# Layer 1 experts of a two-layer mixture kernel: tiles of two 256-slot pieces with one expert each, 53 tiles for 56

**Profile.** How to read it: one execution, slowest core, us unless ns; L and a number is a source line. 1 busy time by engine, 2 the same in 40 slices (tenths; PEclk the granted TensorE clock), 3 DMA queues, 4 the chain that set the end, 5 groups by cost and what they waited for, 6 DMA issues and landing times.

```text
span 1581.0 us, 27347 instructions
## 1 busy us (share of the span) xinstructions
PE 973.6 (62%) x6672; PEld 603.1 (38%) x6673; DVE 965.2 (61%) x1717; ACT 720.3 (46%) x1165; POOL 1080.8 (68%) x1045
## 2 busy tenths in 40 slices
PE   6685333120076767772674542249999999999955
PEld 1243232120043334431353331145555555555535
DVE  5666756640054444442545654527989999999955
ACT  2231212130065555550222221267878888888840
POOL 5000677777657777776276777774888888888884
PEclk9898555555576555555787775559999999999988
DMA  4000000221122222223200003511222222222209
GB/s 91 4 0 0 21 26 24 49 69 30 29 63 68 63 64 64 63 56 92 72 24 22 25 26 66 122 46 33 58 54 51 58 55 55 58 57 57 59 17 244
DMA packets 178204, 84.42 MB, mean 53 GB/s; under 512 B 110671, under 2 KB 162956, under 8 KB 178157
## 3 DMA queue, kind: packets, MB, share of 16 engines
q1 hardware_dynamic: 150972, 57.43, 15.7%
q0 software_dynamic: 26944, 25.97, 5.3%
q10 hardware_dynamic: 240, 0.44, 0.1%
HBM read 30.07 MB, written 33.33 MB: 40 GB/s over the span
## 4 chain that ended last, share of the span: by engine, by line
POOL 43%; issue 30%; PE 11%; DVE 7%; DMA 4%; SPq 3%; POOLq 1%; ACT 1%; DVEq 0%; ACTq 0%
POOL rows_ffn L588 23%; POOL y_ffn L611 17%; PE bank L760 4%; POOL A L341 3%; DMA y_ffn<-A,DIS 2%; SPq L522 1%; PE bank L1082 1%; DMA B<-y_ffn 1%; PE bank L687 1%; PE bank L693 1%; PE bank L701 1%; PE bank L796 1%; SPq L486 1%; PE bank L814 0%; SPq L472 0%
## 5 line engine op out<-in xcount | busy, mean ns | idle before, releaser
L588 POOL DMA_INDIRECT rows_ffn<-ROWS,IDX x392 | 402.2, 1026 | 296.2 <-DVE IDX L1695 175.2
L611 POOL DMA_INDIRECT y_ffn<-A,DIS x450 | 485.5, 1079 | 136.6 <-issue 102.3
L923 PE MATMUL bank<-RINS,WSTK 128*128 128x512 f16 x1232 | 303.8, 382 | 29.3 <-DMA IDS<-rows_ffn 14.8
L1295 ACT ACTIVATE B<-bank,SCL 128x1024 f32<-128x1024 f32 x168 | 187.3, 1115 | 81.5 <-PE bank L923 81.4
L943 PE MATMUL bank<-FB,A 128*128 128x128 f16 (+1 forms) x2464 | 167.7, 221 | 17.9 <-POOL A L341 17.9
L943 PEld LDWEIGHTS bank<-FB,A 128*128 128x128 f16 (+1 forms) x2464 | 149.6, 99 | 70.0 <-POOL A L341 36.4
L1301 ACT ACTIVATE A<-B 128x1024 f16<-128x1024 f32 x168 | 175.9, 1047 | 0.8 <-DVE B L1895 0.8
L923 PEld LDWEIGHTS bank<-RINS,WSTK 128*128 x1232 | 114.4, 98 | 147.8 <-issue 61.0
L341 DVE TENSOR_TENSOR A<-B,A 128x512 f16<-128x512 f32 x168 | 166.5, 991 | 3.5
L1889 DVE SCALAR_TENSOR_TENSOR B<-bank,SCL,B 128x1024 f32<-128x1024 f32 x112 | 143.8, 1284 | 38.2 <-ACT B L1295 25.2
L341 POOL TENSOR_TENSOR A<-B,A 128x512 f16<-128x512 f32 x112 | 132.6, 1184 | 28.0 <-DVE A L341 26.7
(11 more groups left out here) (255 smaller groups left out, 1560.4 us busy)
## 6 DMA issues: line engine op xcount, KB each, us to landing
FB<-RES SPq DMA_DIRECT2D x56, 192.0 KB
RINS<-rows_ffn SPq DMA_DIRECT2D x113, 65.0 KB
y_ffn<-A,DIS POOLq DMA_INDIRECT x450, 2.2
rows_ffn<-ROWS,IDX POOLq DMA_INDIRECT x392, 2.2
A<-y_ffn SPq DMA_DIRECT2D x10, 512.0 KB, 7.4
B<-y_ffn SPq DMA_DIRECT2D x10, 512.0 KB, 7.3
FB<-RES SPq DMA_DIRECT2D x113, 33.5 KB
X<-in_x SPq DMA_DIRECT2D x8, 392.0 KB, 9.4
```

Source lines behind the costliest of these rows:

```text
L588: pool.indirect_dma_start(scr[t], bass.IndirectOffsetOnAxis(ap=IDX[:, k, n:n + 1], axis=0), ROWS[:, n, :], None).then_inc(sem(f"{t}_dispat ...
L611: pool.indirect_dma_start(ybuf[t], bass.IndirectOffsetOnAxis(ap=DI[t][v][:, q:q + 1], axis=0), YG[t][v][:, q, :], None, bounds_check=TOPK ...
L923: m = pe.matmul(duo[up_place(v, p, w)][:, h * l.S:(h + 1) * l.S], WSTK[:, bass.ds(e * l.stk + (2 * n + part) * P, P)], XSW[v], start=(part ...
L1295: act.activation(SILW[b], duo[up_place(v, p, 0)], ACT.Silu, scale=SCL[:, 11:12]).then_inc(sem("silu"), 1)
```

**Starting point.**

| | before |
|---|---|
| median of 3 runs | 1580.45 us (1574.91 to 1583.52) |
| the profiled execution | 1582.78 us, span 1581.0 us |
| mean granted TensorE clock over the span | 0.735 |
| busy over the span | PE 973.6, DVE 965.2, ACT 720.3, POOL 1080.8 us |
| from 1300 to 1400 us | PE 93.8, DVE 91.7, ACT 82.4, POOL 88.2 us, clock 1.00 |

**Task.**

```python
flat = x.reshape(-1, C)
logits = flat @ router_w.T
probs = jax.nn.softmax(logits, axis=-1)
topk_probs, topk_idx = jax.lax.top_k(probs, TOP_K)          # TOP_K = 2, 8 experts
topk_probs = topk_probs / (jnp.sum(topk_probs, axis=-1, keepdims=True) + 1e-09)
...
h1 = jnp.einsum('nc,ehc->neh', flat, w1)                    # H = 682, C = 64
h3 = jnp.einsum('nc,ehc->neh', flat, w3)
h = jax.nn.silu(h1) * h3
y = jnp.einsum('neh,ech->nec', h, w2)
out = jnp.einsum('ne,nec->nc', gates, y)
```

**Modification.** Layer 1 gets `subs = 2`. Its tile stays 512 slots wide for the engines' elementwise work, but it is made of two pieces of 256 slots; each piece has a place and an expert of its own. The count of tiles is now ceil(((25,088 + 8 x 255) // 256) / 2) = 53 (105 pieces are needed at most, and 106 are provided). Per tile SyncE issues two transposing loads, two of row numbers and two of weights (into twice as many weight buffers), TensorE makes the hidden rows in 44 matmuls of 256 columns with two expert registers, and the down-projection takes its weights from the piece's buffer. The tables have 106 entries in place of 56, the zero padding behind each expert is 256 rows. Layer 0 keeps one piece per tile. The scatters, ScalarE's and VectorE's work per tile are as before.

```diff
 class WideLayer(Layer):
+    subs = 2
...
-        self.tiles = (TOKENS * TOPK + experts * (slots - 1)) // slots
+        self.sub = slots // self.subs
+        self.tiles = -(-((TOKENS * TOPK + experts * (self.sub - 1)) // self.sub) // self.subs)
+        self.pieces = self.tiles * self.subs
...
-        RB = {l.tag: [FB[:, v * l.res:(v + 1) * l.res] for v in range(l.ring)] for l in LAYERS}
+        RB = {l.tag: [FB[:, v * l.res:(v + 1) * l.res] for v in range(l.ring * l.subs)] for l in LAYERS}
...
-            n = 32 if l is L0 else 48
+            n = 32 if l is L0 else 48 * l.subs
...
                 def find(i):
-                    return sp.value_load(ROT[0:1, bass.ds(i, 1)], min_val=0, max_val=l.E * l.cap_tiles - 1)
+                    return [sp.value_load(ROT[0:1, bass.ds(l.subs * i + u, 1)], min_val=0, max_val=l.E * l.cap_tiles - 1)
+                            for u in range(l.subs)]
...
+                def load_rows(places, v):
+                    for u, place in enumerate(places):
+                        if l is L1:
+                            at = XSW[v][:, u * l.sub:(u + 1) * l.sub]
+                            n = l.sub // P
+                            sp.dma_start_transpose(at.rearrange("p (o s) -> p o s", o=1),
+                                                   tokens_v[bass.ds(place * l.sub, l.sub), 0:2 * C])\
+                                .then_inc(sem(f"{t}_loaded{v}"), 16)
+                            sp.dma_start(IDS[:, v * l.QS + u * n:v * l.QS + (u + 1) * n],
+                                         ids_v[bass.ds(place, 1), :, :, C:C + 1].rearrange("i p q w -> (i p) (q w)"),
+                                         allow_slow_non_contiguous=True).then_inc(sem(f"{t}_loaded{v}"), 16)
...
+                def load_weights(places, v):
+                    for u, place in enumerate(places):
+                        sp.dma_start(RB[t][v * l.subs + u], RES[:, bass.ds((place // l.cap_tiles) * l.res, l.res)])\
+                            .then_inc(sem(f"{t}_loaded{v}"), 16)
...
                     for h, n in enumerate(chunks(p, w)):
-                        for part in range(2):
-                            m = pe.matmul(duo[up_place(v, p, w)][:, h * l.S:(h + 1) * l.S],
-                                          WSTK[:, bass.ds(e * l.stk + (2 * n + part) * P, P)],
-                                          XSW[v], start=(part == 0), stop=(part == 1))
+                        for u in range(l.subs):
+                            mine = slice(u * l.sub, (u + 1) * l.sub)
+                            for part in range(2):
+                                m = pe.matmul(duo[up_place(v, p, w)][:, h * l.S:(h + 1) * l.S][:, mine],
+                                              WSTK[:, bass.ds(e[u] * l.stk + (2 * n + part) * P, P)],
+                                              XSW[v][:, mine], start=(part == 0), stop=(part == 1))
                     m.then_inc(sem(f"up{w}"), 1)
...
-                        w = RB[t][v][0:r, k * C:(k + 1) * C].bitcast(F16)
                         for q in range(l.QS):
+                            w = RB[t][v * l.subs + q * P // l.sub][0:r, k * C:(k + 1) * C].bitcast(F16)
...
                 def expert(i):
-                    return pe.value_load(EOT[0:1, bass.ds(i, 1)], min_val=0, max_val=l.E - 1)
+                    return [pe.value_load(EOT[0:1, bass.ds(l.subs * i + u, 1)], min_val=0, max_val=l.E - 1) for u in range(l.subs)]
...
-                ends = end.rearrange("p (o e) -> p o e", o=1).to_broadcast([P, l.tiles, E])
+                ends = end.rearrange("p (o e) -> p o e", o=1).to_broadcast([P, l.pieces, E])
```

More of the change, by code:

```diff
@@ L36 @@
 class Layer:
+    subs = 1
     def __init__(self, tag, experts, hidden, slots, ring, chunk_rows, prep_experts, lag, pool_lows, eps_gate):
@@ L44, in __init__ @@
         self.K = len(self.sizes)
-        self.tiles = (TOKENS * TOPK + experts * (slots - 1)) // slots
+        self.sub = slots // self.subs
+        self.tiles = -(-((TOKENS * TOPK + experts * (self.sub - 1)) // self.sub) // self.subs)
+        self.pieces = self.tiles * self.subs
         self.turns = self.tiles // ring
-        self.cap_tiles = -(-TOKENS // slots) + 2
-        self.cap = self.cap_tiles * slots
+        self.cap_tiles = -(-TOKENS // self.sub) + 2
+        self.cap = self.cap_tiles * self.sub
         self.rows = experts * self.cap
@@ L133, in program @@
         HALF2 = sb("HALF2", [P, HALVES])
-        TILEF = sb("TILEF", [P, max(l.tiles for l in LAYERS)])
+        TILEF = sb("TILEF", [P, max(l.pieces for l in LAYERS)])
         ROUTE = sb("ROUTE", [P, TOPK, NTOK], I32)
@@ L144, in program @@
         EXPI = sb("EXPI", [P, EMAX], I32)
-        EOT = sb("EOT", [P, max(l.tiles for l in LAYERS)], I32)
-        ROT = sb("ROT", [P, max(l.tiles for l in LAYERS)], I32)
+        EOT = sb("EOT", [P, max(l.pieces for l in LAYERS)], I32)
+        ROT = sb("ROT", [P, max(l.pieces for l in LAYERS)], I32)
         ZROW = sb("ZROW", [P, EMAX], I32)
@@ L457, in _ @@
                 sp.wait_ge(sem("consts_ready"), 1)
-                zeros = ZEROS[:, 0:l.QS * WORDS]
+                zeros = ZEROS[:, 0:l.sub // P * WORDS]
                 for e in range(l.E):
                     row = sp.value_load(ZROW[0:1, e:e + 1], min_val=e * l.cap, max_val=e * l.cap + TOKENS)
-                    sp.dma_start(scr[t][bass.ds(row, l.S), :].rearrange("(p q) w -> p (q w)", p=P), zeros)\
+                    sp.dma_start(scr[t][bass.ds(row, l.sub), :].rearrange("(p q) w -> p (q w)", p=P), zeros)\
                         .then_inc(sem(t + "_padded"), 16)
-                sp.dma_start(scr[t][l.rows - l.S:l.rows, :].rearrange("(p q) w -> p (q w)", p=P), zeros)\
+                sp.dma_start(scr[t][l.rows - l.sub:l.rows, :].rearrange("(p q) w -> p (q w)", p=P), zeros)\
                     .then_inc(sem(t + "_padded"), 16)
@@ L468, in _ @@
                 tokens_v = scr[t].bitcast(F16)
-                ids_v = scr[t].rearrange("(i q p) w -> i p q w", p=P, q=l.QS)
+                ids_v = scr[t].rearrange("(i q p) w -> i p q w", p=P, q=l.sub // P)
                 def find(i):
-                    return sp.value_load(ROT[0:1, bass.ds(i, 1)], min_val=0, max_val=l.E * l.cap_tiles - 1)
[L474 to L483, removed]
@@ L485, in load_weights @@
-                def load_weights(place, v):
-                    sp.dma_start(RB[t][v], RES[:, bass.ds((place // l.cap_tiles) * l.res, l.res)])\
-                        .then_inc(sem(f"{t}_loaded{v}"), 16)
+                    return [sp.value_load(ROT[0:1, bass.ds(l.subs * i + u, 1)], min_val=0, max_val=l.E * l.cap_tiles - 1)
[11 more added lines that the diff above has]
+                                         allow_slow_non_contiguous=True).then_inc(sem(f"{t}_loaded{v}"), 16)
+                        else:
+                            sp.dma_start(RIN[t][v], rows_v[bass.ds(place, 1), :, :, :].rearrange("i p q w -> (i p) q w"))\
+                                .then_inc(sem(f"{t}_loaded{v}"), 16)
@@ L1726, in route @@
                 link(dve.tensor_tensor(til, CARRY[:, 1, 0:E], CARRY[:, 0, 0:E], ALU.subtract))
-                link(dve.tensor_scalar(EXPI[:, 0:E], til, float(l.S - 1), None, ALU.add))
-                link(dve.tensor_scalar(EXPI[:, 0:E], EXPI[:, 0:E], l.S.bit_length() - 1, None, ALU.logical_shift_right))
+                link(dve.tensor_scalar(EXPI[:, 0:E], til, float(l.sub - 1), None, ALU.add))
+                link(dve.tensor_scalar(EXPI[:, 0:E], EXPI[:, 0:E], l.sub.bit_length() - 1, None, ALU.logical_shift_right))
                 link(dve.tensor_copy(til, EXPI[:, 0:E]))
@@ L1731, in route @@
                 link(dve.tensor_tensor_scan(end, one, til, 0.0, ALU.mult, ALU.add))
-                ends = end.rearrange("p (o e) -> p o e", o=1).to_broadcast([P, l.tiles, E])
-                cmp_ = A[:, 0:E * l.tiles].rearrange("p (i e) -> p i e", e=E)
-                own, start = (A[:, EMAX * l.tiles + k * l.tiles:EMAX * l.tiles + (k + 1) * l.tiles] for k in range(2))
-                link(dve.tensor_tensor(cmp_, ends, TILEF[:, 0:l.tiles].rearrange("p (i o) -> p i o", o=1).to_broadcast([P, l.tiles, E]),
+                ends = end.rearrange("p (o e) -> p o e", o=1).to_broadcast([P, l.pieces, E])
+                cmp_ = A[:, 0:E * l.pieces].rearrange("p (i e) -> p i e", e=E)
+                own, start = (A[:, EMAX * l.pieces + k * l.pieces:EMAX * l.pieces + (k + 1) * l.pieces] for k in range(2))
+                link(dve.tensor_tensor(cmp_, ends, TILEF[:, 0:l.pieces].rearrange("p (i o) -> p i o", o=1).to_broadcast([P, l.pieces, E]),
                                        ALU.is_le))
@@ L1740, in route @@
                 link(dve.tensor_reduce(start, cmp_, AX.X, ALU.max))
-                link(dve.tensor_scalar(EOT[:, 0:l.tiles], own, float(E - 1), None, ALU.min))
-                link(dve.tensor_tensor(start, TILEF[:, 0:l.tiles], start, ALU.subtract))
```

(4 more changed lines are left out.)

**After the run.** About level: a run takes 0.43% less time than it did.

The changed kernel takes 1572.73 us (median of 8 runs, 1569.47 to 1574.71) against 1579.3 us beside it. The ratio is 0.9957, with a 95% interval of 0.9939 to 0.9975: faster by 6.8 us (3.9 to 9.6), where 20 us were forecast. The profiled execution has a span of 1571.4 us, at a mean granted clock of 0.736.

What follows compares the result with a forecast made beforehand. The prediction took GpSimd to bound layer 1's experts at 8.06 us per tile. From 1580.5 us it took 24.2 us for three tiles and added 4 us once: about 1560 us, with a range of 1549 to 1577 us.

Steps and rivals of the forecast that it cites:

- GpSimd as the bound, 8.06 us per tile: Steady part of layer 1's experts: GpSimd is busy 100.4 of 100 us, waits for nobody, and takes 8.06 us per tile.
- The gain of 24 us: Layer 1's experts: three tiles fewer at GpSimd's unchanged 8.06 us each save 24.2 us, all on the path setting the end.
- 22 more matmuls cost at most 0.2 us per tile: TensorE in layer 1's tiles: weight loads should hide behind 256-column matmuls, so the 22 extra pairs add at most 0.2 us.
- The 7.2 us of TensorE per tile: Layer 1's tile on TensorE: 22 x 0.217 + 44 x 0.056 = 7.2 us, 0.8 us under GpSimd's period.
- SyncE's doubled loads: SyncE's queue in layer 1: twice as many loads, but it waits 4.7 of each 8.06 us, so they should be in time.
- The one-time cost of about 4 us: Charged once: the first tile waits for two transposes and two lists of row numbers, and tables are twice as long; 4 us.
- The way to the other side: 44 expert addresses per tile or late loads make TensorE's tile 8.9 us, the time 1604 us; slower by over 0.5%: 0.10.

**Why the prediction was right in its direction and wrong in its size.**

**The main cause.** The change gave TensorE's sequencer, which works off the engine's queue, more than a tile's time of work. It forms an address for each of 44 hidden-row matmuls where there were 22, 0.124 us each, and loads two expert numbers per tile where it loaded one, about 0.77 us each. With its other instructions that is 8.2 us, some 3.5 us more than before and above the 8.06 us of GpSimd, which had been the bound. TensorE then stands idle for 0.94 us in most tiles, and the tile goes from 8.07 to 8.36 us: 53 x 0.29 = 15.4 us of the 24.2 us that three tiles less had brought. Neither part is enough alone. With one load per tile, and the second piece's number worked out in a register instead (which gives it a wrong expert, but the same work), the kernel took 1559.3 us (ratio to the kernel before 0.9863, against 0.9957 for the change), and the tile 8.04 us. With both loads and 22 matmuls of 512 columns (which leaves out each piece's own expert) it took 1555.3 us, and the tile 8.08 us.

**GpSimd as the bound, 8.06 us per tile.** Right for the kernel before, where its work filled 100.4 of 100 us, and right again once a load was gone. The gain of 24 us was there: these two kernels, in which the pause shrank to 0.16 and 0.36 us, were 1.4% faster than the kernel before by their ratios, some 22 us. But GpSimd left TensorE only about 0.8 us of room per tile, and 0.94 us of pause with the rest did not fit in.

**22 more matmuls cost at most 0.2 us per tile.** This is the step that failed. It was worked out from the times of matmuls and weight loads alone, and for these it holds: a matmul of 256 columns with its weight load took 0.109 us against 0.217 for 512. The Trainium skill ("TensorE: Matmul & The Clock Gate", section "Back-to-back issue gap") gives about 81 ns per matmul for streams of load and matmul with 128 columns; here sixteen took 0.89 us, 56 ns each, so the measurement decides. What the sum of the forecast left at nothing is the work of the sequencer: 22 more addresses, 2.7 us, and one more load of an expert number, about 0.77 us. The 7.2 us of TensorE per tile that the prediction added up should have been about 8.2 us, above GpSimd's period, and 8.36 us were measured over a turn.

**Why one load had been free.** It stood at the same place, but the sequencer was about 1.4 us of queued 512-column matmuls ahead when it began. With the matmuls halved to 256 columns the lead was 0.8 us, as an address takes the sequencer longer (0.124 us) than such a matmul takes TensorE (0.109 us). Two loads behind 512-column matmuls paused TensorE for 0.36 us, and one load behind 256-column matmuls for 0.16 us; both fitted under GpSimd's period, and two loads behind 256-column matmuls did not. The Trainium skill ("Perfetto Trace Analysis", section "Sequencer Loop") says that engine instructions are pushed into a queue while control instructions are executed by the sequencer itself. The trace agrees: the two loads ran from 1311.5 us on, and the matmuls queued before them went on starting until 1312.2 us.

**SyncE's doubled loads.** Right for the steady part: they came in time. The queue still waited 17.5 of 100 us, and with all of them kept and one expert load less the tile was back at 8.04 us. Only at the stage's start, where eight loads of weights, begun late, stood ahead of the first transposing load, was that load some 1.5 us late.

**The one-time cost of about 4 us.** Near: from the router's last scatter to the first matmul it was 8.1 us in place of 5.0, 3.1 us more. About half of that lies ahead of the first transposing load, behind eight loads of weights in place of four, which the prediction did not name. Its share of the miss is small, and on the other side.

**The way to the other side** (the address formed 44 times, or late loads, make TensorE's tile 8.9 us) had the right engine and, in the addresses, the larger of the two terms, but too large a size: 8.36 us, less than the break-even at 56 x 8.07 / 53 = 8.53 us. With the two loads moved apart the tile took 8.60 us, and the kernel was no faster than before (1579.7 us against 1577.9).

**What to carry to other kernels.**

When work is cut into pieces with a run-time index each, count the register work on every engine's queue, the loads and the addresses, not only the instructions that use them. It holds up the issue, and whether that shows depends on how long the instructions queued ahead last. Shorter matmuls take away that cover and add addresses, so a load that was free can become a pause. A number that two pieces share, or that can be worked out in a register, is better than a second load, and moving the loads apart did not help here, where the sequencer had no idle time.

**What the runs showed that was not expected.**

A load of one number into a register of TensorE mostly took 0.30 us as an instruction, but some 0.77 us from one to the next with its address and its check. Forming an address took 0.124 us from one to the next, more than the 0.109 us of a 256-column matmul: with the loads apart the sequencer's lead over TensorE fell from 0.7 to 0.4 us over sixteen of them. And a wait in the profile was put down to VectorE, 0.77 to 0.79 us long in three tiles, whose cause was the engine's own queue: its even length, and that the data named were not what the matmuls needed, gave it away.
